# Self-attention of a decoder layer: layer norm on ScalarE, statistics and inputs one body ahead, residual, prologue casts and fold loads in another order

### Which function is being tuned?

```python
def layernorm(x):
    m, v = x.mean(-1), x.var(-1)
    return (x - m) / sqrt(v + 1e-5)

# 16 heads of 32; rotary embedding on q and k; causal softmax
q, k, v = split(layernorm(x) @ w_qkv)
p = softmax(mask(rope(q) @ rope(k).T / sqrt(32)))
x = x + (p @ v) @ w_out
x = x + cross_attention(layernorm(x), context)
x = x + feed_forward(layernorm(x))
```

### What was edited?

- The layer norm of the sequences from 1 on is made by ScalarE, as rstd * x + shift, in place of (x - mean) * rstd on VectorE. It stands at the end of the third group (s = 2) of a body; VectorE's stood in the fourth. GpSimd makes shift = -mean * rstd in two more small operations, and starts the reciprocal one group earlier.
- VectorE's statistics move from groups 1 and 2 to group 0; x is loaded one body earlier.
- The second half of the residual is added between the two `qk_low` of group 1 and not after them.
- Prologue: ScalarE's casts of the weights and VectorE's subtractions stand in another order; TensorE waits for the high part of the weights first and for the low part only at the product that uses it.
- The loads of w_q and w_k, the magnitudes of the last piece and the loads for the cross-attention come one body earlier.

```diff
...
             body(-1)
             body(0)
             body(1)
-            with engine.Fori(1, B // 2 - 1) as j:
+            with engine.Fori(1, B // 2 - 2) as j:
                 body(2 * j, parity=0)
                 body(2 * j + 1, parity=1)
-            body(B - 2)
-            body(B - 1)
-            body(B)
+            for b in range(B - 4, B + 1):
+                body(b)
 
         @block.sync
         def _(sp):
...
             def body(b, parity=None):
                 p = b % 2 if parity is None else parity
                 static = parity is None
-                here, ahead, ahead2, before, before2 = (not static or 0 <= b + n < B for n in (0, 1, 2, -1, -2))
-                if here and ahead2:
-
-                    sp.wait_ge(y_ready, 2 * b + 2)
-                    sp.dma_start(x_in[p][:], token_rows(x_rows, b + 2)).then_inc(x_loaded[p], 16)
+                here, ahead, ahead3, before, before2 = (not static or 0 <= b + n < B for n in (0, 1, 3, -1, -2))
+                if ahead3:
+
+                    sp.wait_ge(y_ready, 2 * b + 4)
+                    sp.dma_start(x_in[1 - p][:], token_rows(x_rows, b + 3)).then_inc(x_loaded[1 - p], 16)
                 if here:
 
                     if before2:
                         sp.wait_ge(x1_ready, 2 * b - 2)
                     sp.dma_start(x_res[p][:], token_rows(x_rows, b)).then_inc(res_loaded[p], 16)
-                if static and b == B - 1:
-
-                    for n, w in enumerate((w_q, w_k)):
-                        sp.wait_ge(w_abs_ready, B - 1 + n)
-                        sp.dma_start(w_raw[n][:], w.rearrange("(c p) n -> p c n", p=128)).then_inc(next_w_loaded, 16)
-                if static and b in (B - 2, B - 1):
-
-                    sp.wait_ge(y_ready, 2 * b + 2)
-                    sp.wait_ge(x1_stored[p], 16)
-                    sp.dma_start(x_in[p][:], token_rows(x1, p)).then_inc(x_loaded[p], 16)
+                if static and b in (B - 3, B - 2):
+
+                    sp.wait_ge(y_ready, 2 * b + 4)
+                    sp.wait_ge(x1_stored[1 - p], 16)
+                    sp.dma_start(x_in[1 - p][:], token_rows(x1, 1 - p)).then_inc(x_loaded[1 - p], 16)
                 if ahead:
                     stack(b + 1, 0)
                 if ahead:
...
 
                     sp.wait_ge(x1_ready, 2 * b)
                     sp.dma_start(token_rows(x1, b - 1), x1_out[1 - p][:]).then_inc(x1_stored[1 - p], 16)
+                if static and b == B - 2:
+
+                    for n, w in enumerate((w_q, w_k)):
+                        sp.wait_ge(w_abs_ready, B - 1 + n)
+                        sp.dma_start(w_raw[n][:], w.rearrange("(c p) n -> p c n", p=128)).then_inc(next_w_loaded, 16)
                 if ahead:
                     stack(b + 1, 1)
 
...
             for tile, value in zip(newton, (-0.5, 1.5, EPS)):
                 nc.gpsimd.memset(tile[:], value).then_inc(pool_step, 1)
             nc.gpsimd.memset(w_total[:], 0.0).then_inc(pool_step, 1)
-            pool.wait_ge(pool_step, 4)
+            nc.gpsimd.memset(minus_one[:], -1.0).then_inc(pool_step, 1)
+            pool.wait_ge(pool_step, 5)
 
             def reciprocal_std(b, p):
 
                 pool.wait_ge(stats_ready, b + 1)
                 if not (isinstance(b, int) and b == 0):
                     pool.wait_ge(rstd_ready, b)
-                n = 6 * b + 4
+                n = 6 * b + 5
                 r0, u = reciprocal_std_steps(nc, pool, pool_step, n, mean_var[p][:, :, 1:2], [rs_tmp[:, k] for k in range(3)], newton)
                 nc.gpsimd.tensor_tensor(rstd[p][:], r0, u, ALU.mult).then_inc(rstd_ready, 1)
+                pool.wait_ge(rstd_ready, b + 1)
+                nc.gpsimd.tensor_tensor(shift[p][:], mean_var[p][:, :, 0:1], rstd[p][:], ALU.mult).then_inc(shift_step, 1)
+                pool.wait_ge(shift_step, 2 * b + 1)
+                nc.gpsimd.tensor_tensor(shift[p][:], shift[p][:], minus_one[:], ALU.mult).then_inc(shift_step, 1)
 
             def rope(b, c):
 
...
                         normalise(4 * b + g, g % 2)
                     if g % 2 == 0 and ahead:
                         rope(b + 1, g + 1)
-                    if g == 2 and ahead2:
+                    if g == 1 and ahead2:
                         reciprocal_std(b + 2, p)
-                if here:
+                if here and not (static and b == B - 1):
                     add_magnitudes(b, p)
+                if static and b == B - 2:
+                    add_magnitudes(B - 1, 1 - p)
 
             whole_run(pool, body)
 
...
                 nc.scalar.copy(w_hi[n][:], w_raw[n % 2][:]).then_inc(w_hi_ready, 1)
 
             weights_high(0)
-            weights_high(1)
 
             def turn_y(b):
 
...
                     act.wait_ge(yt_psum, 2 * b + t + 1)
                     nc.scalar.copy(yt_hi[:, :, t * T:(t + 1) * T],
                                    turned[t][:, 0:KC * T].rearrange("p (c q) -> p c q", c=KC)).then_inc(yt_hi_ready, 1)
+
+            def layernorm(b, p):
+
+                act.wait_ge(shift_step, 2 * b + 2)
+                act.wait_ge(yt_psum, 2 * b)
+                for t in range(2):
+                    nc.scalar.activation(y[:, t, :], x_in[p][:, t, :], ACT.Identity, bias=shift[p][:, t, :],
+                                         scale=rstd[p][:, t, :]).then_inc(y_ready, 1)
 
             def qk_high(b, c):
 
...
                 p = b % 2 if parity is None else parity
                 static = parity is None
                 here, ahead, before = (not static or 0 <= b + n < B for n in (0, 1, -1))
+                ahead2 = not static or b + 2 <= B
                 last = static and b == B - 1
                 if ahead:
                     turn_y(b + 1)
                 if static and b == -1:
+                    weights_high(1)
                     weights_high(2)
-                    weights_high(3)
                 for s in range(NG):
                     prev = here if s else before
                     if here:
...
                         attended(4 * b + s - 1, s, (s - 1) % NG)
                     if here and not last and s < 3:
                         magnitudes(b, p, s)
-                    if last and s == 0:
+                    if s == 2 and ahead2:
+                        layernorm(b + 2, p)
+                    if static and b == -1 and s == 2:
+                        weights_high(3)
+                    if static and b == B - 2 and s == 3:
                         for m in range(3):
-                            magnitudes(b, p, m)
+                            magnitudes(B - 1, 1 - p, m)
 
             whole_run(act, body)
 
...
                 nc.vector.tensor_tensor(w_lo[n][:], w_raw[n % 2][:], w_hi[n][:].bitcast(F32),
                                         ALU.subtract).then_inc(w_lo_ready, 1)
 
-            def statistics(b, p, halves=(0, 1)):
+            def statistics(b, p):
 
                 dve.wait_ge(x_loaded[p], 16 * (b // 2 + 1) if isinstance(b, int) else 8 * b + (16 - 8 * p))
-                for t in halves:
+                for t in range(2):
                     nc.vector.bn_stats(bn[:, t, :], x_in[p][:, t, :]).then_inc(bn_step, 1)
 
             def aggregate(p):
                 nc.vector.bn_aggr(mean_var[p][:, 0, :], bn[:, 0, :])
                 nc.vector.bn_aggr(mean_var[p][:, 1, :], bn[:, 1, :]).then_inc(stats_ready, 1)
 
-            def layernorm(b, p):
-                dve.wait_ge(rstd_ready, b + 1)
-
-                if not (isinstance(b, int) and b == 0):
-                    dve.wait_ge(yt_psum, 2 * b)
+            def first_layernorm():
+                dve.wait_ge(rstd_ready, 1)
                 for t in range(2):
-                    nc.vector.tensor_scalar(y[:, t, :], x_in[p][:, t, :], mean_var[p][:, t, 0:1], rstd[p][:, t, :],
+                    nc.vector.tensor_scalar(y[:, t, :], x_in[0][:, t, :], mean_var[0][:, t, 0:1], rstd[0][:, t, :],
                                             ALU.subtract, ALU.mult).then_inc(y_ready, 1)
 
             def turn_y(b):
...
                     statistics(0, 0)
                     dve.wait_ge(bn_step, 2)
                     aggregate(0)
-                    layernorm(0, 0)
+                    first_layernorm()
                     dve.wait_ge(const_in, 32)
                     nc.vector.tensor_copy(identity_bf[:], identity[0:T, 0:T]).then_inc(consts_ready, 1)
                     nc.vector.tensor_copy(mask_bf[:], mask[:]).then_inc(consts_ready, 1)
...
                     prev = here if s else before
                     if here:
                         maxima(4 * b + s, s % 2)
-                    if s % 2 == 0 and ahead:
+                    first_rope = static and b == -1 and s == 2
+                    if s % 2 == 0 and ahead and not first_rope:
                         rope(b + 1, s)
                     if s == 1 and before:
                         residual(b - 1, 1 - p, 0)
...
                         turn_probs(4 * b + s - 1, (s + 1) % 2, 3)
```

(54 more changed lines are left out.)

### What did one profiled run look like?

How to read it: one execution, slowest core, us unless ns; L and a number is a source line. 1 busy time by engine, 2 the same in 40 slices (tenths; PEclk the granted TensorE clock), 3 DMA queues, 4 the chain that set the end, 5 groups by cost and what they waited for, 6 DMA issues and landing times. The chain is left out here.

```text
span 1499.3 us, 30151 instructions
## 1 busy us (share of the span) xinstructions
PE 1402.9 (94%) x10322; PEld 1117.1 (75%) x10322; DVE 1076.0 (72%) x2049; ACT 787.2 (53%) x2067; POOL 454.3 (30%) x703
## 2 busy tenths in 40 slices
PE   5899999999999999787999999999996899999998
PEld 4788888888888888557999999999995455555553
DVE  5677776777777777436777677677764788898895
ACT  2566555555555555534443443344341566666664
POOL 3566665666666666210000000000000111111110
PEclk9999999999999999798999999999999899999999
DMA  6666666666666666518767656655642522112211
GB/s 194 175 155 159 154 158 147 153 153 154 154 153 154 155 153 153 173 70 221 201 195 210 206 176 204 208 173 182 213 130 75 192 68 80 63 63 71 76 63 42
DMA packets 110368, 220.32 MB, mean 147 GB/s; under 512 B 12832, under 2 KB 44048, under 8 KB 110320
## 3 DMA queue, kind: packets, MB, share of 16 engines
q1 hardware_dynamic: 110320, 219.70, 51.9%
HBM read 132.61 MB, written 28.31 MB: 107 GB/s over the span
## 5 line engine op out<-in xcount | busy, mean ns | idle before, releaser
L349 ACT ACTIVATE sa_probs<-sa_scores,sa_neg_max 112x224 f32<-112x224 f32 x256 | 118.9, 465 | 161.5 <-DVE sa_neg_max L478 161.5
L282 POOL TENSOR_TENSOR sa_probs<-sa_probs,sa_rsums 112x896 f32<-112x896 f32 x64 | 114.3, 1786 | 98.7 <-DVE sa_rsums L483 98.7
L487 DVE COPY sa_probs_t<-sa_turned 112x336 f32<-112x336 f32 x128 | 64.2, 502 | 106.5 <-PE sa_turned L668 106.5
L1595 ACT ACTIVATE ff_gate<-ff_gate_psum,ff_scale_gate 128x512 f32<-128x512 f32 x112 | 74.1, 686 | 102.6 <-PE ff_gate_psum L1792 95.0
L42 POOL TENSOR_TENSOR rs_tmp<-mean_var,newton 112x2 f32<-112x2 f32 x32 | 6.2, 195 | 388.3 <-DVE mean_var L1194 383.0
L272 POOL TENSOR_TENSOR sa_swapped<-sa_swapped,sa_sin 128x448 f32<-128x448 f32 x64 | 75.6, 1181 | 154.4 <-DVE sa_swapped L466 154.4
L1792 PE MATMUL ff_gate_psum<-ff_gate_w,ff_y_t 128*128 128x512 bf16 x448 | 116.7, 383 | 4.3 <-DMA ff_up_w<-w_ternary 4.3
L1798 PE MATMUL ff_up_psum<-ff_up_w,ff_y_t 128*128 128x512 bf16 x448 | 115.9, 381 | 0.0
L1320 PE MATMUL ca_bank<-ca_pt_hi,ca_ctx_hi 125*128 125x224 f32 x384 | 106.2, 277 | 1.5 <-DVE ca_pt_lo L1239 1.5
L1320 PE MATMUL ca_bank<-ca_pt_lo,ca_ctx_hi 125*128 125x224 f32 x384 | 105.2, 274 | 0.0
L1320 PE MATMUL ca_bank<-ca_pt_hi,ca_ctx_lo 125*128 125x224 f32 x384 | 104.9, 273 | 0.0
(11 more groups left out here) (180 smaller groups left out, 4412.9 us busy)
## 6 DMA issues: line engine op xcount, KB each, us to landing
sa_stacked<-sa_parts SPq DMA_DIRECT2D x512, 112.0 KB, 2.3
ca_ctx_t_raw<-in_context_t SPq DMA_DIRECT2D x32, 750.0 KB, 8.3
ca_ctx_raw<-in_context SPq DMA_DIRECT2D x32, 750.0 KB
sa_w_raw<-in_w_pieces SPq DMA_DIRECT2D x16, 768.0 KB, 5.2
ca_w_piece<-in_w_pieces SPq DMA_DIRECT2D x16, 768.0 KB, 5.1
x_in<-in_x SPq DMA_DIRECT2D x16, 448.0 KB, 3.9
sa_x_res<-in_x SPq DMA_DIRECT2D x16, 448.0 KB, 4.7
x<-sa_x_out SPq DMA_DIRECT2D x16, 448.0 KB, 5.7
```

The source lines that it names most:

```text
L282: nc.gpsimd.tensor_tensor(probs[gp][:, :, 0:2 * T], probs[gp][:, :, 0:2 * T], late, ALU.mult)
L349: nc.scalar.activation(probs[gp][:, h, 0:2 * T], scores[0:T, h, 0:2 * T], ACT.Exp, bias=neg_max[gp][:, G + h:G + h + 1], accum_out=sums[gp ...
L487: nc.vector.tensor_copy(probs_t[gp][:, h, :], turned[1][0:T, 0:3 * T]).then_inc(turned_dve, 1)
L1595: nc.scalar.activation(gate[c % 2][:], gate_psum[c % 2][:], ACT.Silu, scale=scale_gate[p][:]).then_inc(gate_ready, 1)
```

### How fast was the old version?

| what | value |
|---|---|
| median of 3 runs | 1500.31 us (1498.19 to 1502.08) |
| the profiled execution | 1501.35 us, span 1499.3 us |
| busy share of the span: TensorE matmul, weight load | 94%, 75% |
| busy share: VectorE, ScalarE, GpSimd | 72%, 53%, 30% |
| TensorE busy from 100 to 200 us | 95.11 us of 100 |
| VectorE, ScalarE, GpSimd busy in that stretch | 71.71, 60.34, 65.09 us |
| granted clock in that stretch; from 30 to 40 us | 1.00; 0.68 |

### What was expected?

TensorE was taken to bound the self-attention stage. Terms 19.1 + 10.2 + 4 gave 33 us at most; with some turning into other waits, 27 us off 1500.3 gave 1473 us, between 1464 and 1486.

### Faster or slower?

Change in run time: -1.2%.

The changed kernel takes 1482.28 us (median of 4 runs, 1480.05 to 1484.26) against 1500.05 us before: a ratio of 0.9881 with a 95% interval of 0.986 to 0.9901. That is 17.8 us less. The profiled execution took 1480.05 us.

What follows compares the result with a forecast made beforehand.

Steps and rivals of the forecast that it cites:

- the two waits of the bodies: TensorE's waits in the 14 self-attention bodies: 19.1 us for y and 10.2 us for the residual, both expected mostly to go.
- the two ends of the stage: Prologue and fold of the self-attention stage: 4 us counted for the prologue's shorter waits, 0 for the fold's.
- The 6 us set aside for other waits: Part of the 33 us maximum expected to turn into other waits, leaving 27 us as the predicted gain.
- The 19.1 us for y: TensorE's turns of y, about 1.3 us per body: ScalarE computes y some 10 us early, so nearly all should go.
- The 10.2 us for the residual: Query and key projections, about 0.7 us in each of 14 bodies: residual ahead of one low-part subtraction, most should go.
- ScalarE's passes: Two passes before a body's last exponentials, about 0.64 us each, 1.3 us together: free within 2.20 us of idle time.
- The prologue: 4 us counted: Prologue waits of 3.0 and 5.0 us shrink; first scores need stacked copies (issue 10.41 us), so 4 of 8 us.
- The fold: 0 counted: Fold's 3.5 us wait shrinks by earlier loads, but these precede the last body's second stack, which may cancel it.
- The strongest way to the other side: Longer ScalarE/VectorE queues delay exponentials or low parts over 2 us per body, last stack stalls 5 us: about 1507 us; slower 0.03.

### Why was the prediction near in the time and wrong in the parts?

The forecast was 1473 us, between 1464 and 1486; 1482.28 us was measured, inside the range. It took 27 us off, and 17.8 us came. That the time lies inside the range is in part luck: the two waits of the bodies, 29.3 us of the sum, brought 13.4 us there in the trace, and the two ends of the stage, 4 us of the sum, brought 8.8 us. The 6 us set aside for other waits stood against a new wait of 8.5 us and 8.0 us of an old one that stayed.

**What made the kernel faster.** Not the layer norm's move. Adding the parts one after another, the prologue, the fold's loads and the earlier input took the kernel from 1500.05 to 1489.48 us; the residual between the two low-part subtractions took it to 1479.19 us; the statistics in group 0 to 1477.41 us, about the same; and the layer norm on ScalarE brought it back up to 1482.28 us. In the traces the first step lies mostly at the two ends of the stage (4.5 us ahead of the first scores, 6.8 us behind the 15th, 1.6 us between them), and the second between them (10.6 us). So about 10 us come from the two ends and 10 us from the residual, and the part that names the change gains nothing: it costs 4.9 us by the medians and 1.8 us in the 14 bodies of the trace. What the earlier input alone does was not tried.

**The 19.1 us for y: right that they go, wrong that they are gained.** This is the step that failed: "nearly all of the 19.1 us should go", counted as if the place of the layer norm in VectorE's queue became free. The wait did go. But the layer norm had been slow because it ran beside GpSimd's scaling of the probabilities, which the reciprocal just ahead of it releases: two passes took 3.12 us there and 1.00 us in the prologue. With the passes gone, the two low-part subtractions moved up beside the scaling and took 3.05 us in place of 1.15 us. So VectorE's queue came out about 0.7 us shorter in a body, from the reciprocal to the last subtraction (4.4 us before, 3.7 after), and a wait for the low part of y, 8.5 us, took the place of the wait for y. With the reciprocal moved behind the subtractions in that group alone, this wait vanished and the kernel took 1469.62 us, 12.7 us less than the changed kernel. That is the test of it, since no work was moved between engines or left out.

**The 10.2 us for the residual: right in itself, undone by another part.** With the residual between the subtractions, and statistics and layer norm as before, the wait is gone and the time falls by 10.3 us, just as counted. The subtraction that it had stood behind took 2.10 us beside GpSimd's scaling, so this wait came from the same neighbour. In the changed kernel 8.0 us of it are back. The statistics in group 0 now stand ahead of the maxima of the second group; its exponentials come later, ScalarE's high part behind them too, and by then GpSimd's scaling has started: the subtraction ahead of the residual takes 1.65 us in place of 0.62 us. My sum had no term for this move. That the statistics delay the maxima is read from the traces' order (in the changed kernel the maxima follow them at once, at 306.26 us; without them VectorE stood idle for 0.37 us for the scores); that the residual's wait appears with their move is measured (none without, 8.1 us with it).

**ScalarE's passes: mis-sized, but without effect.** They were estimated at 0.64 us each from the magnitudes, and take 0.80 us; they still end before the fourth group's maxima are ready (0.42 us of idle time left of 2.20).

**The prologue: 4 us counted, 2.9 us in the trace.** TensorE's two waits there, for the high part of y and for the shuffled products, fell from 8.0 to 2.0 us. The copies for the scores limit the gain, but only now: before the change the first scores came right behind TensorE's own work, and after it they wait 1.7 us for the copies, and two products wait 1.4 us for the low part of the weights. The other kernels with the same prologue began their first scores at 37.74 to 40.43 us, so this gain varies from 1.8 to 4.5 us from run to run.

**The fold: 0 counted, 4.7 us measured.** I let the delayed last copies give the gain back; they did not. I also counted only the wait of 3.5 us. TensorE came out of that wait at a granted clock of 0.55, and its first eight products took 6.5 us; without the wait they take 3.65 us. With the loads of w_q and w_k and the last magnitudes alone put back the kernel took 1486.96 us, 4.7 us more, and the end of the stage in its trace 6.4 us more.

**The strongest way to the other side** named delayed low parts, more than 2 us in each body, by longer queues. Low parts were delayed, by 0.6 us at TensorE, and not by longer queues but by GpSimd beside them.

**Why a subtraction is slow beside GpSimd.** The subtraction that began 0.51 us into GpSimd's scaling ended 0.48 us behind that scaling's end (311.70 + 1.68 = 313.38; 312.21 + 1.65 = 313.86). Two others, of 2.10 us before the change and of 1.77 us in the fourth group after it, also ended 0.48 us behind the end of theirs. The residual beside it, with one input in PSUM, took 0.68 us whether GpSimd was busy or not. The Trainium skill, page "SBUF — State Buffer", section "Who interferes with whom", states that a VectorE instruction with two inputs in SBUF contends with a GpSimd instruction that reads SBUF, that the ports they share are an exclusive lock, and that the order of issue decides which engine blocks. These numbers agree with it: the engine that came second was the slow one, GpSimd too (2.12 us in place of 1.68).

### What carries over to other kernels?

When work leaves a queue, look at what moves up into its place, and at what runs on the neighbouring engine at that time: a slow stretch can belong to the time and not to the instruction. Where one instruction releases a rival engine (here a reciprocal of 0.2 us), first issue the short work that would suffer, and release it then; that one reordering, in two groups, was worth 25.4 us (1482.28 to 1456.91 us), more than the whole change. And try each part of a bundle in a chain: here one part cost 2 to 5 us in a change that was 17.8 us faster.

### What did the runs show of the hardware?

- The same subtraction of 128 x 448 float32 on VectorE takes 0.61 us alone and 1.65 us when GpSimd's scaling (1.68 us) has started half a microsecond before; when the subtraction comes first, it takes 0.62 us and the scaling 2.12 us. Which engine comes first can hang on 0.1 us: a layer-norm pass recorded 0.09 us ahead of GpSimd took 2.05 us, one recorded 0.16 us ahead took 0.50 us.
- A wait of 3.5 us on TensorE cost about 6 us: the eight products behind it ran at a granted clock of 0.55 and took 6.5 us, against 3.65 us without the wait.
- The two waits that the later reciprocals removed, 8.5 and 8.0 us, account for most of the gain in the bodies, but not for all 25.4 us between the medians. From the first to the 15th scores the trace falls from 512.6 to 494.1 us, by 18.5 us: 15.4 us of this are idle time of TensorE that went, and 3.1 us are busy time. Another 2.3 us lie at the end of the stage and 2.6 us behind it, where nothing was changed. Why the busy time fell was not tried.
